# Half-height tiles for the scores and for seven of nine taps of a gated 3x3 convolution

### Which function is being tuned?

```python
xg  = _gn(x)                                        # 32 groups
yc  = relu(einsum('bnhw,mn->bmhw', xg, w_c1) + b_c1)      # 64 channels
c   = einsum('bmhw,nm->bnhw', yc, w_c2) + b_c2            # 256 channels
yd  = relu(conv3x3(xg, w_d1, b_d1))                       # 64 channels
d   = einsum('bmhw,km->bkhw', yd, w_d2) + b_d2            # 9 taps
attn = 1 + tanh(d[:, None] + c[:, :, None])               # 256 x 9
out = x + einsum('bnkhw,onk->bohw', patches(xg) * attn, W)
```

### What was edited?

The scores become pairs of products over 64 partitions: `sc` of channel half 0 is computed from partitions 0 to 63, of half 1 from 64 to 127. For this the taps' part `dpart` and the hidden channels `yc` are laid out twice, once in each half of the partitions, and the first tap has a bf16 product like the others, so 576 steps have one pair each. For taps 1 to 7 of a half the output products are split in the same way: the upper 64 partitions add into one bank of `acc` while the lower 64 add into the other; after six such pairs (the first turn) the two tiles exchange their banks and do six more (the second turn). The second turn waits for the semaphore `turned`, which both tiles raise at the end of the first turn; the scores, and at two steps of a pair a part of the hidden convolution, stand between the turns. Taps 0 and 8 keep the full products. ScalarE writes `yd` in one piece and `yc` in three pieces, four activations in all as before; the output products of the side taps now run over all 64 columns of a row. The lines of a full product are left as they were but for that.

```diff
@@ scores
-                if k == 1 and b == 0:
                     pe.wait_ge(dpart_done, p + 1)
                 for h in range(H):
+                    rows = slice(M * h, M * h + M)
...
                     if k == 0:
-                        ins = nc.tensor.matmul(sc[:, h, :], ws0[:, b, h * P:(h + 1) * P], y[:, b, :],
-                                               start=True, stop=True)
-                    else:
-                        ins = nc.tensor.matmul(sc[:, h, :], dsel[:, b, k - 1, :], dpart[:, q % 2, :],
-                                               start=False, stop=True, skip_group_check=True)
-                    ins.then_inc(s_done, 1)
+                        nc.tensor.matmul(sc[:, h, :], wc2[rows, :], yc[rows, (b + h) % 2, :], start=True, stop=False,
+                                         skip_group_check=True)
+                for h in range(H):
+                    rows = slice(M * h, M * h + M)
+                    nc.tensor.matmul(sc[:, h, :], dsel[rows, b, k, :], dpart[rows, q % 2, :], start=False, stop=True,
+                                     skip_group_check=True).then_inc(s_done, 1)
@@ outputs_tiled, new; outputs stays for taps 0 and 8
+            def outputs_tiled(g, l, turn, turns):
+                k, rows = l % TAPS, output_rows(l)
+                if turn == 0:
+                    pe.wait_ge(lo_done, g + 1 + LO0)
+                else:
+                    pe.wait_ge(turned, 2 * turns)
+                for h in range(H):
+                    for j, (w, v) in enumerate(((wh, uh), (wh, ul), (wl, uh))):
+                        for half in range(2):
+                            m = (k + 1 + turn + half) % 2
+                            part = slice(M * half, M * half + M)
+                            ins = nc.tensor.matmul(
+                                acc[:, m, :].rearrange("p (r c) -> p r c", c=COLS)[:, rows],
+                                w[part, h, ORDER[k], m * P:(m + 1) * P], v[part, l % 4, rows, h, :],
+                                start=False, stop=False, skip_group_check=True)
+                            if turn == 0 and h == H - 1 and j == 2:
+                                ins.then_inc(turned, 1)
+                if turn == 1:
+                    ins.then_inc(used, 1)
@@ the order of a step on TensorE (not the last steps of the launch)
+                        if k == TAPS - 1 or not ahead:
+                            if ahead:
+                                scores(g + LEAD, la, p + (1 if e + LEAD >= STEPS else 0))
+                            if e == ROW_SUMS_AT and not final:
+                                row_sums(p + 1)
+                            outputs(g, l, n)
+                            continue
+                        if k == 0:
+                            outputs(g, l, n)
+                            if e == TAP_PRODUCTS_AT and not final:
+                                tap_products(p + 1)
+                            if e == CHANNEL_AT and not final:
+                                channel_slots(p + 1, 0)
+                                channel_slots(p + 1, 1)
+                        else:
+                            outputs_tiled(g, l, 0, TILED * p + tiled_steps(e))
+                        scores(g + LEAD, la, p + (1 if e + LEAD >= STEPS else 0))
+                        if e in CONV_AT and not final:
+                            count = len(slots) // len(CONV_AT)
+                            conv_slots(p + 1, (q + 1) % PAIRS, CONV_AT.index(e) * count, count,
+                                       i + 1 if q == 2 and not last else None)
+                        if k > 0:
+                            outputs_tiled(g, l, 1, TILED * p + tiled_steps(e))
@@ ScalarE: the hidden channels (before: four activations of 64 partitions in hidden, at steps 13 and 14)
+            def hidden_d(p):
+                act.wait_ge(rows_summed, p + 1)
+                nc.scalar.activation(yd[:], yp[:, 0, :], ACT.Relu, bias=vec[:, 0:1],
+                                     scale=wdescale[:, 0:1]).then_inc(y_done, 1)
+
+            def hidden_c(p):
                 act.wait_ge(conv_done, p + 1)
+                nc.scalar.activation(yc[:, 0, :], yp[:, 1, :], ACT.Relu, bias=vec[:, 1:2], scale=wdescale[:, 1:2])
+                for half in range(2):
+                    rows, other = slice(M * half, M * half + M), slice(M - M * half, P - M * half)
+                    ins = nc.scalar.activation(yc[other, 1, :], yp[rows, 1, :], ACT.Relu, bias=vec[rows, 1:2],
+                                               scale=wdescale[rows, 1:2])
                 ins.then_inc(y_done, 1)
@@ tap_products
-                for b in range(2):
-                    rows = slice(M * b, M * b + M)
-                    ins = nc.tensor.matmul(yp[rows, 0, :], wd2[rows, :], y[rows, b, :], start=True, stop=True)
-                ins.then_inc(d_done, 1)
+                nc.tensor.matmul(yp[:, 0, :], wd2[:], yd[:], start=True, stop=True).then_inc(d_done, 1)
```

More of the change, by code:

```diff
@@ L33 @@
 I32 = mybir.dt.int32
+U16 = mybir.dt.uint16
 ALU = mybir.AluOpType
@@ L56 @@
 WINDOWS = (0, 3, 1, 2)
-M12_AT, HIDDEN_D_AT, HIDDEN_C_AT, TAP_BIAS_AT = 10, 13, 14, 15
-SPLIT_TAPS_AT = 15
+M12_AT, HIDDEN_D_AT, TAP_BIAS_AT, HIDDEN_C_AT = 10, 12, 13, 14
+SPLIT_TAPS_AT = 14
 CONV_AT = (0, 5)
-ROW_SUMS_AT, CHANNEL_AT, TAP_PRODUCTS_AT = 8, 9, 11
+ROW_SUMS_AT, TAP_PRODUCTS_AT, CHANNEL_AT = 8, 9, 9
 MEAN_AT, VAR_AT = 12, 14
@@ L63, with build @@
 XT_SLOTS = 3
-def build(nc, x, w_d1, w_c1, w_out, w_s0, w_d2, vecs, delta, group_avg, row_mix, out):
+def build(nc, x, w_d1, w_c1, w_out, w_c2, w_d2, vecs, delta, group_avg, row_mix, out):
     B, C, R, COLS = x.shape
@@ L112, in build @@
         wcl = sb("wcl", [P, H, M], F16)
-        ws0 = sb("ws0", [P, 2, C])
-        wd2 = sb("wd2", [P, M])
-        dsel = sb("dsel", [P, 2, TAPS - 1, P], BF16)
+        wc2 = sb("wc2", [P, P])
+        wd2 = sb("wd2", [P, P])
+        dsel = sb("dsel", [P, 2, TAPS, P], BF16)
         rmix = sb("rmix", [P, P])
@@ L120, in build @@
         vec = sb("vec", [P, 8])
-        tbias = sb("tbias", [P, H])
         wmax = sb("wmax", [P, 3])
@@ L128, in build @@
         wdescale = sb("wdescale", [P, 3])
-        yscale = sb("yscale", [P, 2])
         bnst = sb("bnst", [P, H, CHUNKS // H, 6])
@@ L142, in build @@
         rstd = sb("rstd", [P, H])
-        y = sb("y", [P, 2, N])
-        dsel16 = y[:].rearrange("p b n -> p (b n)").bitcast(F16)
+        yd = sb("yd", [P, N])
+        yc = sb("yc", [P, 2, N])
         dsb = sb("dsb", [P, N])
@@ L189, in build @@
         wlo_done = sem("wlo_done")
-        const_done = sem("const_done")
         chain = sem("chain")
@@ L210, in build @@
         m12_done = sem("m12_done")
+        rows_summed = sem("rows_summed")
         conv_done = sem("conv_done")
         y_done = sem("y_done")
-        taps_begun = sem("taps_begun")
         d_done = sem("d_done")
@@ L222, in build @@
         lo_done = sem("lo_done")
+        turned = sem("turned")
         used = sem("used")
@@ L252, in _ @@
             load_image(0)
-            sp.dma_start(ws0[:], w_s0).then_inc(c_loaded, 16)
+            sp.dma_start(wc2[:], w_c2).then_inc(c_loaded, 16)
             sp.dma_start(wd2[:], w_d2).then_inc(c_loaded, 16)
-            sp.dma_start(dsel16, delta.rearrange("p b k c -> p (b k c)")).then_inc(c_loaded, 16)
+            sp.dma_start(dsel[:].rearrange("p b k c -> p (b k c)").bitcast(U16), delta.rearrange("p b k c -> p (b k c)")).then_inc(c_loaded, 16)
             sp.dma_start(rmix[:], row_mix).then_inc(c_loaded, 16)
@@ L394, in tanh @@
                     nc.scalar.activation(t[:, :, h, :], sc[:, h, :].rearrange("p (r c) -> p r c", c=COLS), ACT.Tanh,
-                                         bias=tbias[:, h:h + 1]).then_inc(t_done, 1)
+                                         bias=vec[:, 2 + h:3 + h]).then_inc(t_done, 1)
             def high(g, l):
@@ L415, in keep_m12 @@
                 nc.scalar.activation(m12[:], yp[:, 1, :], ACT.Copy).then_inc(m12_done, 1)
-            def hidden(p, n):
-                act.wait_ge(conv_done, p + 1)
-                for b in range(2):
[L421 to L424, removed]
+            def hidden_d(p):
[3 more added lines that the diff above has]
+            def hidden_c(p):
+                act.wait_ge(conv_done, p + 1)
+                nc.scalar.activation(yc[:, 0, :], yp[:, 1, :], ACT.Relu, bias=vec[:, 1:2], scale=wdescale[:, 1:2])
[3 more added lines that the diff above has]
+                                               scale=wdescale[rows, 1:2])
                 ins.then_inc(y_done, 1)
@@ L439, in _ @@
             act.wait_ge(norm_loaded, 2 * 16)
-            act.wait_ge(const_done, 1)
             keep_m12(0)
@@ L443, in _ @@
             rows_high(1, 1, 1)
-            hidden(0, 0)
-            hidden(0, 1)
+            hidden_d(0)
+            tap_bias(0)
+            hidden_c(0)
             rows_high(1, 1, 2)
-            tap_bias(0)
             def step(i, l, last):
```

(95 more changed lines are left out.)

### Where does the old version spend its time?

How to read it: one execution, slowest core, us unless ns; L and a number is a source line. 1 busy time by engine, 2 the same in 40 slices (tenths; PEclk the granted TensorE clock), 3 DMA queues, 4 the chain that set the end, 5 groups by cost and what they waited for, 6 DMA issues and landing times.

```text
span 2283.8 us, 33937 instructions
## 1 busy us (share of the span) xinstructions
PE 2203.6 (96%) x10976; PEld 982.0 (43%) x11104; DVE 1801.3 (79%) x1829; ACT 1588.0 (70%) x2117; POOL 701.1 (31%) x513
## 2 busy tenths in 40 slices
PE   2699999999999999999999999999999999999998
PEld 1244444444444444444444444444444444444444
DVE  6679777897778977798877977879777897787776
ACT  1667767767767767766777766777767777776765
POOL 1623333333332323333333333333333233333100
PEclk9799999999999999999999999999999999999999
DMA  3011111300113100131100311102111201111101
GB/s 143 19 57 55 38 38 39 111 19 19 38 39 111 38 20 19 39 111 38 38 15 25 111 37 38 39 35 78 38 37 39 93 20 38 38 38 37 38 7 49
DMA packets 27754, 107.11 MB, mean 47 GB/s; under 512 B 1952, under 2 KB 2336, under 8 KB 27296
## 3 DMA queue, kind: packets, MB, share of 16 engines
q1 hardware_dynamic: 27264, 104.57, 12.6%
q10 hardware_dynamic: 288, 0.07, 0.0%
HBM read 71.08 MB, written 33.55 MB: 46 GB/s over the span
## 4 chain that ended last, share of the span: by engine, by line
PE 93%; issue 2%; DVE 2%; ACT 1%; POOL 1%; another core or an unknown queue 0%; ACTq 0%; DVEq 0%; POOLq 0%
PE acc L809 64%; PE yp L835 11%; PE sc L786 9%; PE sc L783 5%; PE yp L854 2%; PE yp L866 1%; PE yp L846 1%; ACT t L394 1%; DVE bnst L551 0%; POOL xt L288 0%; DVE u L640 0%; POOL xn L310 0%; DVE ul L648 0%; DVE xn L595 0%
## 5 line engine op out<-in xcount | busy, mean ns | idle before, releaser
L394 ACT ACTIVATE t<-sc,tbias 128x512 f32<-128x512 f32 x1152 | 714.7, 657 | 623.1 <-remote 304.8
L640 DVE SCALAR_TENSOR_TENSOR u<-t,xn 128x1024 f32<-128x1024 f32 x576 | 702.4, 1219 | 439.8 <-ACT t L394 437.5
L809 PE MATMUL acc<-uh,wh 128*128 128x504 f16 (+3 forms) x2304 | 870.7, 378 | 2.6 <-DVE osb L660 2.6
L809 PE MATMUL acc<-uh,wl 128*128 128x504 f16 (+3 forms) x2304 | 869.6, 377 | 0.0
L809 PE MATMUL acc<-ul,wh 128*128 128x504 f16 (+3 forms) x2304 | 869.6, 377 | 0.0
L648 DVE TENSOR_TENSOR ul<-u,uh 128x1024 f16<-128x1024 f32 x576 | 710.5, 1234 | 0.2 <-ACT uh L401 0.2
L288 POOL TENSOR_TENSOR xt<-xn 128x528 f32<-128x528 f32 x248 | 382.9, 1545 | 793.0 <-DVE ul L648 542.0
L401 ACT ACTIVATE uh<-u 128x1024 f16<-128x1024 f32 x576 | 608.8, 1057 | 1.4 <-PE acc L809 0.7
L293 POOL TENSOR_TENSOR xtl<-xt,xth 128x528 f16<-128x528 f32 x248 | 302.9, 1222 | 594.3 <-DVE ul L648 591.9
L809 PEld LDWEIGHTS acc<-uh,wh 128*128 128x128 f16 x2304 | 226.4, 98 | 324.4 <-issue 35.1
L809 PEld LDWEIGHTS acc<-uh,wl 128*128 128x128 f16 x2304 | 225.5, 98 | 267.3
(11 more groups left out here) (74 smaller groups left out, 820.0 us busy)
## 6 DMA issues: line engine op xcount, KB each, us to landing
xraw<-in_x_dram SPq DMA_DIRECT2D x32, 1024.0 KB, 8.8
osb<-in_x_dram SPq DMA_DIRECT2D x32, 1024.0 KB, 5.2
out_dram<-osb SPq DMA_DIRECT2D x32, 1024.0 KB, 4.0
wstage<-in_w_out_dram SPq DMA_DIRECT2D x1, 1280.0 KB, 15.1
osb<-in_w_out_dram SPq DMA_DIRECT2D x1, 1024.0 KB, 16.4
uh<-in_w_d_dram SPq DMA_DIRECT2D x1, 576.0 KB, 3.9
y<-in_delta_dram SPq DMA_DIRECT2D x1, 512.0 KB, 12.3
ws<-in_w_s_dram SPq DMA_DIRECT2D x1, 256.0 KB, 12.8
```

Source lines behind the costliest of these rows:

```text
L394: nc.scalar.activation(t[:, :, h, :], sc[:, h, :].rearrange("p (r c) -> p r c", c=COLS), ACT.Tanh, bias=tbias[:, h:h + 1]).then_inc(t_done, 1)
L640: nc.vector.scalar_tensor_tensor(out=u[:, l % 2].rearrange("p (r c) -> p r c", c=COLS), in0=t[:].rearrange("p r h c -> p (r h) c"), scalar ...
L809: ins = nc.tensor.matmul(into, w[:, h, tap, cols], v[:, l % 4, rows, h, cells], start=(k == 0 and h == 0 and j == 0), stop=(k == TAPS - 1 ...
```

### How long did it take before?

| | |
|---|---|
| time, median of 3 runs | 2282.26 us |
| time of the profiled execution | 2285.85 us |
| span of the profiled execution | 2283.8 us |
| granted clock of TensorE, mean | 0.993 |
| TensorE (PE) busy | 2203.6 us, 96% |
| weight loads (PEld), beside PE | 982.0 us, 43% |
| VectorE (DVE) busy | 1801.3 us, 79% |
| ScalarE (ACT) busy | 1588.0 us, 70% |
| GpSimd (POOL) busy | 701.1 us, 31% |

### What was expected?

The prediction took TensorE, with 93% of the chain of waits, to bound the kernel: -145 (scores) + 22 (output pairs) + 46 (turn wait) + 15 (array/tile changes) + 15 (VectorE last) = -47 us, 2235 us, 8 in 10 between 2160 and 2295.

### Faster or slower?

Slower: a run takes 14.2% more time than it did.

The change makes the kernel slower: 2607.89 us, the median of 4 runs (2602.66 to 2611.55), against 2282.40 us before in the same session. The ratio is 1.1424, with a 95% interval of 1.1404 to 1.1444: 325 us more.

A forecast was written before the change was run, and what follows sets the result against it.

The forecast's parts named there:

- Two half-height tiles run side by side: Paired score tiles: 576 pairs of half-height bf16 tiles cost 121 us instead of 215 if both tiles run together, 94 less.
- strongest way to a slower kernel: Tiled output products: tiles sharing all columns overlap worse, 0.25 us a pair, 160 us more, about 2395 us; slower 0.19.
- the main cost: New wait between the two turns of tiled output products: 0.12 us in each of 384 steps, 46 us.
- The score work lies on the path, 145 us: TensorE's score products: 94 us saved on bf16 scores and 51 us on float products, both on the path.
- 15 us for steps in which VectorE ... now comes last: Allowance of 15 us for steps where VectorE, not TensorE, finishes last.
- the 6.8 us in 70: VectorE's free time in the stretch with most VectorE work, where it is busy 63.20 us.
- The clock was left at full: TensorE busy 69.79 of 70 us at full clock in the busiest VectorE stretch; no term for a lower clock.

### Why was the prediction wrong?

The forecast was 2235 us, 47 less than before; measured were 2607.89, 325 more. The main cause of the measured outcome is an order that the forecast did not price. At the first tap of a half the change puts the full output products directly behind those of the last tap, ahead of that step's scores and hidden convolution. They must wait until VectorE has drained the accumulators, and VectorE drains in program order, behind the gate and the split that stand ahead of the drain, and at the borders between two pairs behind the normalising of new rows too. The trace after shows 205.9 us of TensorE waiting for drains, against 2.6 before. Moving the drain one step earlier in VectorE's program, and nothing else, brought 2324.42 us, so under the new order 283 of the 325 us hang on that one place. The new order put into the kernel before, without a tile, cost 235 us; undoing it under the tiles gave back 301. These three numbers measure one loss from three sides and don't add up.

Point by point:

- **Two half-height tiles run side by side: right.** The forecast took pairs 0.22 us apart from the column tiles and feared, as its strongest way to a slower kernel, that tiles that share all columns would overlap worse. They start 0.21 to 0.22 us apart. The Trainium skill, "TensorEngine Tiling (Array Packing)", section Tiling Modes, says that tiles operate independently, and under Restrictions and Gotchas that different row tiles must write different PSUM banks at one time. The trace agrees with the first in the number above; every pair here writes two banks, so no run shows the second.
- **The wait between the turns as "the main cost", 0.12 us a step: wrong size.** From the scores between the turns to the first pair of the second turn there are 0.26 us (1300.84 to 1301.10) where a pair costs 0.22: 0.04 us. Where nothing else held it up, the tiled step went from 3.02 to 2.86 us, so there the saving of 0.16 us was real.
- **The score work lies on the path, 145 us: only while the other engines follow.** That was argued from a chain in which TensorE had 93%. With the scores, the hidden convolution and the tap products put back ahead of the first tap's outputs, and all tiles kept, the kernel took 2293.00 us, 0.4% above the kernel before; TensorE was busy 53.7 us less than before and idle 60.6 us more. Leaving out half of VectorE's split as well brought 2251.39 us. So VectorE's work stood close behind TensorE and holds it back as soon as TensorE gets shorter steps.
- **"15 us for steps in which VectorE ... now comes last": the step that failed.** I took the 6.8 us in 70 that VectorE had free as slack of a sum; the wait for its drains alone measured 205.9 us. What counts is when one VectorE operation, the drain, can begin. In the kernel before, the scores and products of the hidden channels filled 2.2 us between the last product of tap 8 and the first of tap 0, and the drain fitted in just there. The reorder removed that cover. The stall then held back the scores that the next gates need: 12.8 us passed between two scores, and ScalarE idled 8.62 us ahead of the next tanh.
- **The clock was left at full: wrong.** It fell from 0.993 to 0.953 in the mean. In the stretch of the stall it was 0.87, with products of 0.63 us in place of 0.38: after 2.1 us of waiting the array went to the lower of its two levels (1.2 GHz, not 2.4) for most of twelve products, which together took 4.29 us instead of some 2.6. The tiled stretch ahead of it ran at 1.00. The Trainium skill, "TensorE: Matmul & The Clock Gate", Part 1, says that a clock gate passes half or all of the pulses by how busy the array has been; the trace agrees: the products began 0.22 us apart before the fall and 0.42 us apart after it.

What stays open: why the kernel with the first tap's order undone is not faster than before by what a tiled step saves. One part is seen but untested: the change also put the products of the image statistics, once in an image, ahead of their step's scores, and TensorE waits 23.6 us for their input where it waited 0.8 us before. The shorter split gave 42 us, in part by shortening this wait (to 16.2 us) and the one for the drains; the rest was not parted.

### What carries over to other kernels?

Before moving work ahead of or behind a point where a buffer is handed over, ask what the moved work was hiding. Here scores and convolution covered a drain, and their place was worth more than all the work that the tiles saved. On an engine that runs in program order, the time of a release is set by what stands ahead of it: go through that, operation by operation. And a chain with 93% on one engine says who ends last now, not how far behind the next engine is: look at the loop between the other engines before counting a saving in full.

### What did the runs show of the hardware?

- Two tiles of 64 rows by 128 columns, each adding into its own accumulator bank, kept up 0.21 to 0.22 us a pair of 512 columns at full clock, the distance of one full product; exchanging the banks over a semaphore cost 0.04 us when another pair stood between.
- Products at the lower clock followed many of TensorE's waits for a drain, and not always at once. After a wait of 2.09 us they came 0.66 us after the restart (0.38 us at 1328.52, 0.50 at 1328.74, 0.63 at 1329.03); after one of 4.04 us the first product already lasted 0.58 us. With nearly all of these waits gone, the same products were back at 380 ns in the mean, from 441.
